# One-product bias spread, gates I and O taken in parts for two steps, and step 2's input products amid step 1's, in an LSTM and Fourier feed-forward kernel

**Trace summary.** One profiled execution on the slowest core, in us unless ns is written; L12 is line 12 of the kernel. 1 busy time (PEld: TensorE's weight loads), 2 busy tenths in 40 slices (PEclk: granted clock), 3 DMA queues, 4 the chain that ended last, 5 costly groups with the idle time before them and its releaser, 6 DMA issues.

```text
span 218.6 us, 2817 instructions; the slowest of 8 cores (215.1 to 218.6 us)
## 1 busy us (share of the span) xinstructions
PE 207.2 (95%) x956; PEld 168.7 (77%) x956; DVE 152.8 (70%) x336; ACT 93.4 (43%) x152; POOL 36.8 (17%) x56
## 2 busy tenths in 40 slices
PE   6899999899799999999999999999999999999980
PEld 4587788688489889888887888788888888888870
DVE  5829589699977576998791699637970588136964
ACT  3768767740776302273512633165213551136051
POOL 4102003024000040000220016001510023001274
PEclk9999999999999999999999999999999999999997
DMA  5899999821420033430315023340335012310015
GB/s 132 204 330 289 287 336 303 311 95 51 70 26 0 3 96 96 144 99 22 123 48 169 23 83 101 121 132 0 98 106 139 0 49 51 101 43 0 0 50 190
DMA packets 19816, 24.70 MB, mean 113 GB/s; under 512 B 2005, under 2 KB 10965, under 8 KB 19546
## 3 DMA queue, kind: packets, MB, share of 16 engines
q1 hardware_dynamic: 19506, 24.13, 37.2%
q10 hardware_dynamic: 296, 0.40, 0.5%
HBM read 17.97 MB, written 6.55 MB: 112 GB/s over the span
## 4 chain that ended last, share of the span: by engine, by line
PE 69%; SPq 11%; DMA 7%; DVE 5%; POOL 2%; issue 2%; ACT 1%; POOLq 1%; DVEq 0%; ACTq 0%
PE psum L504 64%; SPq L400 10%; DMA u_lo_o_raw<-u 7%; PE psum L595 2%; POOL y_late L1382 2%; PE psum L592 2%; PE psum L593 1%; DVE x_bn L983 1%; SPq L378 1%; DVE x_tile L1079 1%; POOLq L106 1%; ACT u_hi_o L749 0%; POOL y_rstd L1363 0%; DVE gate_f L1008 0%; DVE h_bn L983 0%
## 5 line engine op out<-in xcount | busy, mean ns | idle before, releaser
L1363 POOL TENSOR_TENSOR h_rstd<-h_ve,minus_half 128x1 f32<-128x1 f32 x8 | 5.3, 665 | 90.7 <-DVE h_ve L987 90.7
L1363 POOL TENSOR_TENSOR x_rstd<-x_ve,minus_half 128x1 f32<-128x1 f32 x16 | 14.5, 907 | 33.5 <-DVE x_ve L987 33.5
L504 PE MATMUL psum<-w_hi,left_hi 128*128 128x512 f32 x60 | 17.0, 399 | 0.0
L804 ACT COPY psum<-bias_all 128x512 f32<-128x512 f32 x28 | 16.5, 592 | 0.8
L792 ACT ACTIVATE gate_c<-psum 128x512 f32<-128x512 f32 x8 | 4.8, 601 | 27.8 <-PE psum L504 27.8
L504 PE MATMUL psum<-w_hi,left_lo 128*128 128x512 f32 x60 | 16.5, 392 | 0.0
L504 PE MATMUL psum<-w_lo,left_hi 128*128 128x512 f32 x60 | 16.2, 391 | 0.0
L1030 DVE TENSOR_TENSOR left_lo<-xn,left_hi 128x512 fp32r<-128x512 f32 x5 | 3.4, 689 | 17.8 <-ACT left_hi L767 17.8
L504 PE MATMUL psum<-u_hi,left_lo 128*128 128x512 f32 x56 | 15.5, 392 | 0.0
L504 PE MATMUL psum<-u_hi,left_hi 128*128 128x512 f32 x56 | 15.5, 392 | 0.0
L504 PE MATMUL psum<-u_lo,left_hi 128*128 128x512 f32 x56 | 15.1, 392 | 0.0
(11 more groups left out here) (177 smaller groups left out, 511.5 us busy)
## 6 DMA issues: line engine op xcount, KB each, us to landing
w_lo_raw<-w SPq DMA_DIRECT2D x4, 512.0 KB, 14.4
u_lo_raw<-u SPq DMA_DIRECT2D x4, 512.0 KB, 16.6
stage<-spectrum SPq DMA_DIRECT2D x2, 1024.0 KB, 16.6
blocks_x<-xn SPq DMA_DIRECT2D x7, 256.0 KB, 2.1
x<-blocks_x SPq DMA_DIRECT2D x28, 64.0 KB, 2.0
blocks_x<-gate_f SPq DMA_DIRECT2D x5, 256.0 KB, 2.0
xn<-blocks_x SPq DMA_DIRECT2D x20, 64.0 KB, 2.3
blocks_h<-gate_io SPq DMA_DIRECT2D x5, 256.0 KB, 2.0
```

Source lines behind the costliest of these rows:

```text
L504: return pe.matmul(bank, left, right, start=False, stop=last, skip_group_check=True)
L804: act.copy(psum[:, bank_of(t, g), :], bias_all[:, g, :]).then_inc(seeded[bank_of(t, g)], 1)
L1363: pool.tensor_tensor(r[:, t, :], ve[:, t, :], minus_half[:], ALU.pow).then_inc(ready, 1)
```

**Starting point.**

| | before |
|---|---|
| time, median of 3 runs | 222.73 us (221.51 to 224.99) |
| the profiled execution's own time | 220.28 us |
| its span, slowest core (all: 215.1 to 218.6) | 218.6 us |
| TensorE products busy | 207.2 us, 95%, 956 instructions |
| VectorE busy | 152.8 us, 70%, 336 instructions |
| ScalarE busy | 93.4 us, 43%, 152 instructions |
| GpSimd busy | 36.8 us, 17%, 56 instructions |
| TensorE busy from 0 to 10 us | 7.43 us |
| TensorE busy from 40 to 50 and from 50 to 60 us | 9.30 and 8.50 us |
| DMA share, 10 to 40 us | 0.95 to 0.99 |
| granted TensorE clock, 0 to 200 us | 1.00 of full speed |

**Computes.**

```python
x = x + layernorm(lstm(layernorm(x), w, u, bias))
x = x + layernorm(ffn(layernorm(x), w_real + 1j * w_imag, ffn_bias))

def step(h, c, x_t):                       # lstm, steps 0 to 7 in turn
    g = x_t @ w + bias + h @ u             # w and u: 512 x 2048, four gates of 512
    i, f, o = sigmoid(g[:, :1536])         # 512 columns each
    c = f * c + i * tanh(g[:, 1536:])
    return o * tanh(c), c

def ffn(x, w, bias):
    return real(ifft(fft(x) @ w)) + bias   # 512 columns in, 512 out
```

**Patch.** Bias: the high rows of the bias stand in partitions 0 to 3 and the low rows in 32 to 35 of one tile, so that one product spreads a gate's bias in place of two. The products for I, O and F, which stood amid gate C's, go ahead of `first_c_parts`; blank products there and two of the three opening ones are gone, and two more come before. The input parts of gate I for steps 0 and 1 are taken together quarter by quarter of the contraction, with w of I loaded and split in four pieces; those of O by halves; F's has the turn of h(0) in its middle. Step 2's input parts of C, I and F move amid the recurrent parts of step 1, that of O behind the turn of h(1); gate C's goes to another bank. Input parts from step 2 on take the products with the low part of x last. On VectorE the first spectrum rows are folded ahead of the low part of h(1), x(3) is normalized between the two halves of the fold, and the statistics of h(1) and x1(1) go to step 2. On ScalarE the edge row and the basis come after the cast of h(1), and the cast of x(3) moves within step 2. Cut to its core:

```diff
@@ -67,17 +67,25 @@
     def bank_of(t, g):
+        if (t, g) == (2, C):
+            return X2_BANK
         return {C: F, I: Y_BANK, O: X2_BANK}[g] if t == 0 else g
     def read_before(t, g):
         if t < 2:
             return (C, 1) if (t, g) == (1, F) else None
+        if (t, g) == (2, C):
+            return O, 1
+        if (t, g) == (3, C):
+            return C, 2
         return g, t - 1 if g == F else t
     def seed_count(t, g):
         assert t > 0
+        if g == C and t > 1:
+            return 1 if t == 2 else t - 1
         return t
@@ -87,7 +95,7 @@
     def pieces(load):
-        if load == WEIGHTS[0]:
+        if load in WEIGHTS[:2]:
             return [slice(k, k + 1) for k in range(KC)]
         return [slice(0, 2), slice(2, 4)]
...
@@ -118,7 +126,8 @@
         psum = ctx.enter_context(nc.psum_tensor("psum", [P, 8, 512], F32))
         SPREAD_ORDER = (C, I, O, F)
-        SPREAD_BANK = {C: F, I: Y_BANK, O: X2_BANK, F: H_BANK}
+        HI_ROWS, LO_ROWS = slice(0, 4), slice(32, 36)
+        SPREAD_BANK = {C: F, I: Y_BANK, O: X2_BANK, F: O}
         M_BANKS = (X_BANK, X2_BANK, Y_BANK, H_BANK)
         ident = sb("ident", [P, P])
...
@@ -476,7 +486,7 @@
             def turn_first_x():
                 pe.wait_ge(xn_ready, 1)
-                for bank, half, turned in zip((X_BANK, X2_BANK), HALVES, (first_half_turned, x_turned)):
+                for bank, half, turned in zip((H_BANK, X_BANK), HALVES, (first_half_turned, x_turned)):
                     for k in range(KC // 2):
                         mm = pe.transpose(psum[:, bank, k * P:(k + 1) * P], xn[:, half][:, k * P:(k + 1) * P], ident[:])
                     mm.then_inc(turned, 1)
...
@@ -503,28 +513,74 @@
             def add_to(bank, left, right, last=False):
                 return pe.matmul(bank, left, right, start=False, stop=last, skip_group_check=True)
-            def x_part(t, g):
-
-                load, bank = ("w", g), psum[:, bank_of(t, g), :]
-                first_use = t == (1 if g == F else 0)
-                hi, lo = (side[0 if t == 0 else 1] for side in (left_hi, left_lo))
+            def wait_opened(t, g):
+
                 if t == 0:
                     pe.wait_ge(bias_ready, SPREAD_ORDER.index(g) + 1)
                 else:
                     pe.wait_ge(seeded[bank_of(t, g)], seed_count(t, g))
                 pe.wait_ge(x_hi_ready, t + 1)
-                for ks in (range(KC // 2), range(KC // 2, KC)) if first_use else [range(KC)]:
-                    for k in ks:
-                        if first_use:
-                            wait_split_hi(load, k)
-                        add_to(bank, hi[:, k, :], w_hi[g][:, k, :])
-                    pe.wait_ge(x_lo_ready, t + 1)
-                    for k in ks:
-                        add_to(bank, lo[:, k, :], w_hi[g][:, k, :])
+
+            def first_hi_products(t, g, ks):
+
+                bank = psum[:, bank_of(t, g), :]
+                for k in ks:
+                    wait_split_hi(("w", g), k)
+                    add_to(bank, left_hi[t][:, k, :], w_hi[g][:, k, :])
+                pe.wait_ge(x_lo_ready, t + 1)
+                for k in ks:
+                    add_to(bank, left_lo[t][:, k, :], w_hi[g][:, k, :])
+
+            def first_lo_products(t, g, ks):
+
+                bank = psum[:, bank_of(t, g), :]
+                for k in ks:
+                    wait_split(("w", g), k)
+                    mm = add_to(bank, left_hi[t][:, k, :], w_lo[g][:, k, :], last=t == 0 and k == KC - 1)
+                if ks[-1] == KC - 1:
+                    mm.then_inc(x_done, 1)
+
+            def first_i_parts():
+
                 for k in range(KC):
-                    if first_use:
-                        wait_split(load, k)
-                    mm = add_to(bank, hi[:, k, :], w_lo[g][:, k, :], last=t == 0 and k == KC - 1)
+                    for t in range(2):
+                        wait_opened(t, I)
+                        first_hi_products(t, I, [k])
+                    for t in range(2):
+                        first_lo_products(t, I, [k])
+
+            def first_o_parts():
+
+                for t in range(2):
+                    wait_opened(t, O)
+                    first_hi_products(t, O, [0, 1])
+                for t in range(2):
+                    first_lo_products(t, O, [0, 1])
+                turn_x(2)
+                for t in range(2):
+                    first_hi_products(t, O, [2, 3])
+                    first_lo_products(t, O, [2, 3])
+
+            def first_f_part():
+
+                wait_opened(1, F)
+                first_hi_products(1, F, [0, 1])
+                turn_h(0)
+                first_hi_products(1, F, [2, 3])
+                first_lo_products(1, F, [0, 1, 2, 3])
+
+            def x_part(t, g):
+
+                bank = psum[:, bank_of(t, g), :]
+                hi, lo = left_hi[1], left_lo[1]
+                wait_opened(t, g)
+                for k in range(KC):
+                    add_to(bank, hi[:, k, :], w_hi[g][:, k, :])
+                for k in range(KC):
+                    add_to(bank, hi[:, k, :], w_lo[g][:, k, :])
+                pe.wait_ge(x_lo_ready, t + 1)
+                for k in range(KC):
+                    mm = add_to(bank, lo[:, k, :], w_hi[g][:, k, :])
                 mm.then_inc(x_done, 1)
             def c_products(t, k, last=False):
@@ -546,6 +602,7 @@
                 c_products(0, 0)
                 turn_x(1)
                 c_products(0, 1)
+                c_products(0, 2)
                 pe.wait_ge(seeded[C], 1)
                 pe.wait_ge(x_hi_ready, 2)
                 bank = psum[:, bank_of(1, C), :]
@@ -556,17 +613,13 @@
                 pe.wait_ge(x_lo_ready, 2)
                 for k in range(KC // 2):
                     add_to(bank, left_lo[1][:, k, :], w_hi[C][:, k, :])
-                spread_bias(I)
-                c_products(0, 2)
-                spread_bias(O)
                 c_products(1, 2)
-                spread_bias(F)
                 c_products(0, 3, last=True).then_inc(x_done, 1)
                 c_products(1, 3, last=True).then_inc(x_done, 1)
             def h_part(t, g):
-                load, bank = ("u", g), psum[:, g, :]
+                load, bank = ("u", g), psum[:, bank_of(t, g), :]
                 hi, lo = left_hi[0], left_lo[0]
                 pe.wait_ge(h_hi_ready, t)
                 for ks in (range(KC // 2), range(KC // 2, KC)) if t == 1 else [range(KC)]:
...
@@ -647,19 +700,17 @@
             def spread_bias(g):
                 bank, row = psum[:, SPREAD_BANK[g], :], pick[:, COLUMN_OF_GATE[g], :]
-                pe.matmul(bank, row, bias_hi[:], start=True, stop=False)
-                pe.matmul(bank, row, bias_lo[:], start=False, stop=True).then_inc(bias_spread, 1)
+                pe.matmul(bank, row, bias_split[:], start=True, stop=True).then_inc(bias_spread, 1)
             def turn_h(t):
                 pe.wait_ge(h_ready, t + 1)
-                if t == 0:
-                    pe.wait_ge(bias_ready, SPREAD_ORDER.index(F) + 1)
                 at_least(pe, h_lo_ready, t)
                 turn(H_BANK, h_tile, h_turned)
             def make_g():
+                pe.wait_ge(gate_read[C], 3)
                 pe.wait_ge(t_hi_ready, 1)
                 pe.wait_ge(t_lo_ready, 1)
                 for j in G_ORDER:
...
@@ -676,27 +727,33 @@
                         m_chunks(d, (1, KC - 1)).then_inc(m_done, 1)
             pe.wait_ge(blank_ready, 1)
-            for bank in (C, I, O):
-                mm = blank_products(bank)
-            mm.then_inc(banks_opened, 1)
+            blank_products(C)
             fill(WARM_PRODUCTS, H_BANK)
             pe.wait_ge(pick_ready, 1)
-            pe.wait_ge(bias_hi_ready, 1)
+            pe.wait_ge(bias_hi_ready, 2)
             pe.wait_ge(bias_lo_ready, 1)
             spread_bias(C)
+            spread_bias(I)
             fill(1, H_BANK)
             pe.wait_ge(ident_ready, 1)
             turn_first_x()
-            fill(3, H_BANK)
+            spread_bias(O)
+            blank_products(I).then_inc(banks_opened, 1)
+            spread_bias(F)
             first_c_parts()
-            x_part(0, I)
-            x_part(1, I)
-            x_part(0, O)
-            turn_x(2)
-            x_part(1, O)
-            turn_h(0)
-            x_part(1, F)
-            for t in range(1, T):
+            first_i_parts()
+            first_o_parts()
+            first_f_part()
+            h_part(1, C)
+            x_part(2, C)
+            h_part(1, I)
+            h_part(1, F)
+            x_part(2, I)
+            h_part(1, O)
+            x_part(2, F)
+            turn_h(1)
+            x_part(2, O)
+            for t in range(2, T):
                 for g in (C, I, F):
                     h_part(t, g)
                 if t == 2:
@@ -705,8 +762,6 @@
                 if t < T - 1:
                     x_part(t + 1, C)
                     x_part(t + 1, I)
-                    if t == 1:
```

(141 more changed lines are left out.)

**Forecast.** TensorE was taken to bound the kernel, so savings in its stream or two waits reach the end: 1.4 + 0.9 + 1.5 = 3.8 us, 3.4 us kept after small costs. Predicted 219.3 us, range 217.0 to 221.9.

**Outcome.** New time over old: 0.9852, so faster.

| | before | after |
|---|---|---|
| time, median of 6 runs each, on one chip | 222.44 us (221.12 to 224.99) | 219.34 us (218.05 to 220.24) |
| ratio, 95% interval | | 0.9852 (0.9806 to 0.9899) |
| time of the profiled execution | 220.28 us | 219.10 us |
| its span, slowest core; fastest core | 218.6; 215.1 us | 217.3; 211.3 us |
| TensorE products of the slowest core | 207.2 us, x956 | 205.2 us, x950 |

The change makes the kernel 1.5% faster, 3.1 us. A later pair of the same two kernels measured 0.986 (0.9802 to 0.9918). The page after, of core 1, begins with these lines: six products fewer (956 to 950), and TensorE busy but for the first slices, the sixth (27 to 33 us), the last, and a dip in slices 21 and 22 (109 to 119 us).

The account below looks back on a forecast made before the run.

Parts of the forecast that it names:

- 3.8 us of gain on TensorE's path up to step 2: Sum of three terms on TensorE: bias products 1.4 us, waits for u of gate O 0.9 us, for h(1) 1.5 us.
- two small costs: Folded spectrum rounded late on VectorE, up to 0.5 us back; bias work in the first 8 us, some tenths more.
- Six products at 0.24 us, 1.4 us: Step 0: three bias products go, three replace blank products ahead of gate C; TensorE saves 6 x 0.24 = 1.4 us.
- The waits for u of gate O, 0.9 us, and for h(1), 1.5 us, vanish: TensorE's cast waits at 40.8 and 57.1 us go, covered by moved input parts and earlier casts: 0.9 and 1.5 us.
- The cover itself: Two input parts of step 2, 24 products or 5.5 us, stand ahead of u(O), so its casts end before TensorE needs them.
- The folded spectrum may be late, up to 0.5 us: Second half, rounded on VectorE, has 2.1 us of slack; TensorE comes about 4 us earlier, so up to 0.5 us may return.
- The first 8 us, some tenths: Bias takes two loads, two casts and one more GpSimd step ahead of x's scale factor, costing some tenths.

**Why the prediction came out right, and by which steps.**

The prediction said 219.3 us, and 219.34 us was measured; the kernel before measured 222.44 us beside it, so the gain was 3.1 us where 3.4 us was forecast. It came from 3.8 us of gain on TensorE's path up to step 2, less 0.4 us for two small costs. On the core whose trace was read the 3.8 us are right (3.7 us). But that core did not keep them, and two effects that the prediction does not have, one either way, are each over 1 us.

The main cause of the measured 3.1 us is that TensorE's stream of the first two steps became shorter, by the six products and the waits that went: 1.9 us up to step 1's recurrent part and 1.1 us in step 1 on the mean core, of which the layout gives 0.1 us. Over the rest of the kernel about 1 us more comes from where the tiles lie; the layout alone, on the kernel before, measured a ratio of 0.9929 (0.9889 to 0.9969), 1.6 us. On the two slowest cores 3.8 and 4.3 us were given back in steps 3 to 5, because ScalarE held gate F of step 2 behind the cast of x(3), the input of the next step. With only that cast moved to a later place in step 2 the kernel took 215.60 us, ratio 0.9739, on another chip than the change (0.9852); on one chip the two took 216.17 and 217.84 us. On a third chip, whose granted clock fell to 0.81 in stretches, the kernel with the cast moved and six more products was no faster than the changed one (221.86 and 221.43 us).

- **Six products at 0.24 us, 1.4 us.** Right where TensorE waits for nothing: with six products put back in their places the stretch up to step 1's recurrent part took 22.45 us where undisturbed cores had taken 21.1 us. On cores that wait at the start of step 1 most of it is taken up, and up to step 2 the mean core pays 0.5 us. The ratio of that kernel, 0.994 against 0.985, is no measure of the six products: two of its cores also lost 1.7 us each to a lower clock. What the prediction did not have is that the change takes out more of this stretch than the six products, on an undisturbed core 2.4 us (23.46 to 21.07 us); 1.4 us of it are the six products, 0.2 us the rate, and 0.8 us products that used to start late, most of them behind pieces of w. Whether the quarters of gate I or VectorE's order did that was not tried.
- **The waits for u of gate O, 0.9 us, and for h(1), 1.5 us, vanish.** They did; neither is in the trace after, and step 1 went from 25.33 to 22.64 us on the core that was read, 2.7 us for the 2.4 us forecast. What does not hold is that this is the gain of the kernel: only two of eight cores waited for u of gate O before and six for h(1), and the mean core gained 1.1 us in step 1. TensorE now comes to step 1 earlier, and three of eight cores wait there 0.4 to 0.65 us for the cast of h(0). That the order on VectorE and ScalarE is what removed the wait for h(1) was argued, not tried by itself. The cover itself is worth more than the old wait showed. With TensorE's old order of step 1 in the changed kernel, step 1 takes 25.26 us instead of 22.80 us on the mean core, because most of what was gained ahead of it is then waited away behind u: step 2 begins at 55.4 us, against 55.8 us before the change. It is worth 3.1 us of time (218.74 and 215.60 us, both on one chip, the second with the cast of x(3) moved).
- **The folded spectrum may be late, up to 0.5 us.** It was not: on core 1 its second half was ready at 63.2 us and first used at 64.87 us. The search for a late hand-over on the moved path was right, but it looked at VectorE alone. The one that was late was the next entry on ScalarE, the cast of x(3), which waited up to 3.9 us for a DMA. Before, x(3) had landed by 55.2 us on a fast core and was cast at 58.5 us, 3 us of slack, and on the two cores with a slow read it landed 0.03 and 0.1 us ahead of its cast. The change makes its blocks 5 us later, while step 2 comes 3 us earlier, and the cast, now behind gate I, still stands ahead of a gate, F.
- **The first 8 us, some tenths.** Gate C's first product started at 8.44 us instead of 8.36 us on the mean core.
- **Missed: the rate.** The prediction took the products' cost as fixed. The change moved the operands to multiples of 1024 bytes, and products start 0.2267 us apart instead of 0.2289 us. Over the 806 full-size products less the first 50, that is 1.7 us if nothing takes it up; the stages of the traces show 1.1 us of it, and the layout alone measured 1.6 us (0.7 to 2.5).
- **Missed: the slowest of eight.** The sum was made on one core's trace. The time is the slowest core's, and a read of blocks that takes 5 us on one core or two of eight in an execution sets it as soon as something on the path waits for the read. A second loss can follow. In ten executions of the changed kernel on chips with a full clock nine cores show a mean clock under 0.987, all with spans of 216 us or more; in 26 of the kernel before and in eight with the cast moved none does. With six products put back two such cores could be read: a wait of 2 us in step 4, then 3.5 us at half clock.

So the forecast of 3.4 us and the mean core's 3.35 us agree, but 1.1 to 1.6 us of the latter are the layout's. The order and the bias gave the mean core 1.8 to 2.3 us, and with the cast of x(3) out of the way 2.9 to 3.4 us (4.5 us less the layout's, from a trace on another chip). The path up to step 2 was forecast by its mechanism; that the total fits is partly luck, because the faster products made up for much of what the cast of x(3) took.

**What to carry to other kernels.**

When work is moved earlier, go down the list of each engine that runs in order and ask of each entry that waits for a DMA what stands behind it; a cast with up to 3 us of slack became the entry that set the time because it stayed ahead of a gate, and moving it alone gave 0.8 to 1.1% on two of three chips. On several cores read the stretch that was changed on all of them before pricing it: a wait that only two of eight cores have is not worth its length, and a landing that is slow on any one core is. And look at changes of tile sizes and fillers as changes of speed: they are the part of a diff that no order of work explains. Do not price a part by the kernel's time when its run has other losses in it: the six products cost 1.3 us on a free core, 0.5 us on the mean core, and the run's ratio said 0.9%.

**What the runs showed of the hardware.**

- The same 128x128 by 128x512 products in float32r start 0.2289 us apart with operands at bytes 14464 and 92352 of a partition and 0.2267 us apart with them at 17408 and 93184, at a granted clock of 1.00, on every core of two traced executions with the old places and of nine with the new ones. The Trainium skill (SBUF — State Buffer, Operand start alignment) gives the alignment that is legal and says that it is "about legality, not speed"; the difference is beyond what it states.
- A read of 64 KB of blocks took 2.0 to 2.1 us from issue to landing in the median of the 544 reads of an execution (2.2 us in one of eleven). The last of the four reads of x(3) took over 4 us, at most 5.9 us, on one to four of eight cores in seven of the eleven, not always the same ones.
- After a pause the first four products take longer: on core 1 after the change, behind a wait of 0.29 us, 1.03 us (140.17 to 141.20) where four in an unbroken stream take 0.91 us. A wait costs some 0.12 us more than its length; step 2's first 12 products, with two such starts before the change, took 3.00 us and now take 2.72 us.
- After waits of 2.0 us (one of 1.98 us; two of 0.58 and 1.47 us, 3.2 us from the first one's begin to the second one's end) the granted clock fell to 0.50, the lower of its two levels, for 3.5 us. Products then started 0.43 us apart instead of 0.227 us, and the core lost 1.7 us. In the changed kernel's own trace waits of 0.82 and 1.63 us on core 1 and of 0.74 and 1.72 us on core 6 had no such effect.
- On one of the three chips of the experiments the granted clock fell to 0.81 in stretches between 15 and 60 us, on some cores again between 95 and 115 us, and the medians before and after lay 0.1% apart there instead of 1.4 to 1.5%.
